# Written half-slot places and chunk lists in the schedule of a fused decoder layer

**Profiler page.** The page is one execution under the profiler, slowest core; times in us unless marked ns, Lnnn a source line. Parts: engine busy times, 40 slices in busy tenths (PEclk is TensorE's granted clock), DMA queues, the critical chain, the costliest instruction groups (busy, mean ns, idle before and its releaser), DMA issues. The chain is left out here.

```text
span 1082.9 us, 23755 instructions
## 1 busy us (share of the span) xinstructions
PE 938.9 (87%) x8545; PEld 542.9 (50%) x8674; DVE 738.9 (68%) x1932; ACT 679.5 (63%) x1371; POOL 394.0 (36%) x551
## 2 busy tenths in 40 slices
PE   2557568999999999999999999999999999997593
PEld 1234335555655565556555655565556544443372
DVE  6022378677877787778777877788778888882353
ACT  1234335777777777776777778767876766676110
POOL 5445432452245324433443244324432210110155
PEclk9579799999999999999999999999999999999697
DMA  6484773376227632673276327641653111121320
GB/s 198 122 266 147 242 232 105 97 236 202 89 90 227 210 102 90 214 221 103 74 230 207 118 66 227 204 132 58 197 191 100 41 54 42 46 80 35 77 80 17
DMA packets 129751, 148.01 MB, mean 137 GB/s; under 512 B 13154, under 2 KB 115147, under 8 KB 127331
## 3 DMA queue, kind: packets, MB, share of 16 engines
q1 hardware_dynamic: 123555, 141.06, 41.6%
q10 hardware_dynamic: 4800, 3.42, 1.0%
q0 software_dynamic: 1280, 2.01, 0.5%
HBM read 91.28 MB, written 55.00 MB: 135 GB/s over the span
## 5 line engine op out<-in xcount | busy, mean ns | idle before, releaser
L911 DVE TENSOR_REDUCE mx<-bank 128x1 f32<-128x512 f32 x768 | 502.1, 686 | 134.1 <-PE bank L1105 107.0
L777 ACT ACTIVATE pr<-bank 128x512 f32<-128x512 f32 x832 | 469.1, 602 | 186.3 <-PE bank L1105 176.3
L1105 PE MATMUL bank<-qs,ks_raw 128*128 128x256 bf16 x1664 | 309.3, 273 | 14.1 <-issue 7.2
L1105 PE MATMUL bank<-ks_raw,qs 128*128 128x512 bf16 (+1 forms) x895 | 262.5, 330 | 16.2 <-DVE mx L911 12.1
L691 POOL TENSOR_TENSOR zp<-zp,smx 128x512 f32<-128x512 f32 x128 | 132.9, 1039 | 288.2 <-DVE smx L958 288.2
L1105 PE MATMUL bank<-pr,vb 128*9 128x256 f32 x3328 | 221.6, 380 | 1.7
L1105 PEld LDWEIGHTS bank<-qs,ks_raw 128*128 128x128 bf16 x1664 | 155.1, 98 | 107.6 <-ACT pr L777 23.6
L1105 PEld LDWEIGHTS bank<-ks_raw,qs 128*128 128x128 bf16 x1024 | 88.8, 97 | 149.9 <-DVE mx L911 113.8
L958 DVE CUSTOM_DVE_ANT_0 zp<-bank,bias_raw 128x256 f32<-128x256 f32 x256 | 97.8, 419 | 94.8 <-PE bank L1105 63.4
L1105 PEld LDWEIGHTS bank<-pr,vb 128*9 128x9 f32 x3328 | 68.9, 90 | 94.7 <-issue 37.9
L818 ACT ACTIVATE pT<-bank 128x512 f32<-128x512 f32 x128 | 76.8, 600 | 31.5 <-PE bank L1161 31.5
(11 more groups left out here) (181 smaller groups left out, 890.5 us busy)
## 6 DMA issues: line engine op xcount, KB each, us to landing
d_rel<-qe SPq DMA_DIRECT2D x128, 256.0 KB, 3.5
bias_raw<-d_rel SPq DMA_DIRECT2D x64, 512.0 KB, 4.6
ks_raw<-d_k SPq DMA_DIRECT2D x96, 300.8 KB
d_k<-kp SPq DMA_DIRECT2D x24, 401.0 KB, 5.2
ctxs<-in_ctx_dram SPq DMA_DIRECT2D x8, 768.0 KB, 5.3
sq<-d_sq SPq DMA_DIRECT2D x32, 144.0 KB
sk<-d_sk SPq DMA_DIRECT2D x96, 48.0 KB
qs<-d_q SPq DMA_DIRECT2D x32, 144.0 KB
```

The costliest lines, as they stand in the source:

```text
L777: nc.scalar.activation(pr[:, n % NPR, :], b_sc[n % 3][:, :], ACT.Exp, scale=SCALE).then_inc(s_ex, 1)
L911: nc.vector.tensor_reduce(mx4[:, h, st, c % NFC:c % NFC + 1], bank[:, 0:CH], AX, ALU.max).then_inc(s_mr, 1)
L1105: return nc.tensor.matmul(dst, lhsT, rhs, start=start, stop=stop, skip_group_check=shared)
```

**Starting point.**

| what | value |
|---|---|
| measured time, median of 3 | 1086.35 us |
| profiled execution: its time, its span | 1085.02 us, 1082.9 us |
| TensorE (PE) busy | 938.9 us, 87% |
| weight loads (PEld) | 542.9 us, 50% |
| VectorE (DVE) busy | 738.9 us, 68% |
| ScalarE (ACT) busy | 679.5 us, 63% |
| GpSimd (POOL) busy | 394.0 us, 36% |
| mean granted TensorE clock | 0.955 |

**Task.**

```python
x = layernorm(x + self_attention(x))          # scores + 2 * relative position term, softmax
x = layernorm(x + cross_attention(x, ctx))    # 256 queries against 1601 context rows, softmax
x = layernorm(x + moe(x))                     # top-1 of 8 experts, capacity 320, d_ff 512
# cross attention, per batch and head
scores = einsum('bhsd,bhtd->bhst', q, k) / sqrt(8)
out    = einsum('bhst,bhtd->bhsd', softmax(scores), v)
# moe: position in the expert by a running count over all tokens; rows past the capacity pass unchanged
```

**Modification.** Every job gets a written place. A place may be a half or a quarter: `at` files it under floor(2j), so the half slot is now written, not cut by count, and the order inside a half is by the written place. Most places are those of before, moved by 0 to 2.5 slots; the scores and transposes of self attention, for instance, sat on whole slots in strides of 2 and now sit on 45.5, 57.75, 59.25 and so on. For quads 4 to 27 of 32 the number of chunks in each of the 13 slots comes from `CHUNKS`, one list for each quad of a batch; the first four and the last four keep the formula. No instruction's work, tile or buffer changes. The loads and stores keep their slots but for a few that follow the queries' places.

```diff
     def at(j, name, b, arg=0):
-        plan.setdefault(j, []).append((name, b, arg))
+        plan.setdefault(math.floor(2 * j), []).append((j, name, b, arg))
+
+    def in_two(j):
+        return [[job[1:] for job in sorted(plan.get(2 * j + i, ()), key=lambda job: job[0])] for i in range(2)]
+
+    def jobs(j):
+        one, two = in_two(j)
+        return one + two
...
+    WHEN = {
+        "ctxT": (11.5, 13, 22, 24),
+        "kp": (13.5, 14.5, 23.5, 25.5),
+        "vp": (55.5, 56.5, 57, 58.75),
+        "qe": (13.5, 15.5, 17.5, 19.5, 22.5, 24, 26, 28.5, 29.5, 35, 35.5, 37.5, 40.5, 42.5, 44.5, 46.5),
+        "sc": (30, 32, 34, 36, 39, 41, 43, 45.5, 48, 50, 52, 54, 57.75, 59.25, 61.25, 63.25),
+        "pt": (33, 35, 37, 39, 42, 44, 46, 48, 51, 53, 55.5, 57.5, 60, 62.5, 64, 66),
+        "pv": (40, 49, 58.25, 67),
+        "so": (50, 68),
+        "xT": (-20.5,),
+        "qk": (-18.5,),
+        "v": (-18,),
...
+        "x2T": (5.5,),
+        "rl": (6,),
+        "rexp": (8,),
+        "choose": (9,),
+        "cum": (10.5,),
+        "place": (11.75,),
+        "mT": (-9, 4, 17, 30),
+        "co": (26.75, 52.75),
+    }
...
-        at(k0 - 20, "xT", b)
-        at(k0 - 19, "qk", b)
-        at(k0 - 19, "qksplit", b)
...
-        for c in range(NCH):
-            at(k0 + (11, 13, 22, 24)[c], "ctxT", b, c)
-            at(k0 + (12, 14, 23, 25)[c], "kp", b, c)
-            at(k0 + (12, 14, 23, 25)[c], "ksplit", b, c)
-            at(k0 + 55 + c, "vp", b, c)
+        for name in ("xT", "qk", "v", "ctxT", "kp", "vp", "qe", "sc", "pt", "pv", "so", "soT", "wp", "norm1", "x1T",
+                     "cq"):
+            for arg, when in enumerate(WHEN[name]):
+                at(k0 + when, name, b, arg)
+                if name in BESIDE:
+                    at(k0 + when, BESIDE[name], b, arg)
...
-            q0 = k0 + QE0 + 9 * g
-            for i in range(QH):
-                at(q0 + 2 * i, "qe", b, g * QH + i)
-                at(q0 + 17 + 2 * i, "sc", b, g * QH + i)
-                at(q0 + 17 + 2 * i, "sub", b, g * QH + i)
-                at(q0 + 20 + 2 * i, "pt", b, g * QH + i)
...
-            at(q0 + 27, "pv", b, g)
...
+    CHUNKS = ((0, 3, 2, 3, 1, 3, 2, 3, 3, 0, 3, 0, 3),
+              (1, 2, 1, 3, 2, 1, 1, 2, 3, 1, 3, 3, 3),
+              (1, 2, 2, 1, 3, 0, 2, 3, 3, 2, 3, 2, 2),
+              (1, 1, 2, 3, 3, 2, 2, 3, 2, 2, 2, 1, 2))
...
             count = max(0, min(3, want, UQ - given), UQ - given - 3 * (TT - 1 - i))
+            if NQ <= q < NQ * (B - 1):
+                count = CHUNKS[q % NQ][i]
...
-        def in_two(j):
-            jobs = plan.get(j, [])
-            mid = (len(jobs) + 1) // 2
-            return jobs[:mid], jobs[mid:]
```

More of the change, by code:

```diff
@@ L1 @@
+import math
 import concourse.bass as bass
@@ L61, in at, with ahead @@
     def at(j, name, b, arg=0):
-        plan.setdefault(j, []).append((name, b, arg))
-    QE0 = 13
-    for b in range(B):
+        plan.setdefault(math.floor(2 * j), []).append((j, name, b, arg))
[4 more added lines that the diff above has]
+        return one + two
+    QE0 = 13
+    WHEN = {
+        "ctxT": (11.5, 13, 22, 24),
[10 rows of a table added]
+        "soT": (69,),
+        "wp": (70,),
+        "norm1": (71.5,),
+        "x1T": (72,),
+        "cq": (73,),
+        "coT": (2,),
+        "xo": (3,),
+        "norm2": (4,),
+        "x2T": (5.5,),
[7 more added lines that the diff above has]
+    }
+    BESIDE = {"qk": "qksplit", "kp": "ksplit", "sc": "sub", "wp": "dev1", "cq": "qsplit"}
+    def ahead(b):
         k0 = SLOTS * b - AHEAD
-        f0 = SLOTS * (b + 1)
         at(k0 - 28, "xload", b)
         at(k0 - 26, "cload", b)
-        at(k0 - 20, "xT", b)
-        at(k0 - 19, "qk", b)
-        at(k0 - 19, "qksplit", b)
+        at(k0 - 14, "sqstore", b)
         if b == 0:
             at(k0 - 19, "fills", b)
-        at(k0 - 18, "v", b)
-        at(k0 - 14, "sqstore", b)
-        if b == 0:
             at(k0 - 14, "estore", b)
@@ L88, in decoder_layer @@
         at(k0 + 28, "kstore", b)
         for g in range(NQ):
-            q0 = k0 + QE0 + 9 * g
-            for i in range(QH):
-                at(q0 + 2 * i, "qe", b, g * QH + i)
-                at(q0 + 17 + 2 * i, "sc", b, g * QH + i)
-                at(q0 + 17 + 2 * i, "sub", b, g * QH + i)
-                at(q0 + 20 + 2 * i, "pt", b, g * QH + i)
-            at(q0 + 3, "relstore", b, 2 * g)
-            at(q0 + 7, "relstore", b, 2 * g + 1)
-            at(q0 + 9, "biasload", b, g)
-            at(q0 + 27, "pv", b, g)
@@ L100, in decoder_layer @@
-            if g % 2:
-                at(q0 + 28, "so", b, g // 2)
+            last = [k0 + when for when in WHEN["qe"][QH * g:QH * (g + 1)]]
+            at(math.floor(last[1]) + 1, "relstore", b, 2 * g)
+            at(math.floor(last[3]) + 1, "relstore", b, 2 * g + 1)
+            at(math.floor(last[3]) + 3, "biasload", b, g)
             at(k0 + 68 + TT * g, "kload", b, g)
             at(k0 + max(79, 69 + TT * g), "qload", b, g)
-            m0 = SLOTS * b + TT * (g + 1) - LEAD
+        at(k0 + math.floor(WHEN["cq"][0]) + 2, "qstore", b)
@@ L105, in decoder_layer @@
+    for b in range(B):
+        ahead(b)
+        f0 = SLOTS * (b + 1)
+        for g in range(NQ):
+            m0 = SLOTS * b + WHEN["mT"][g]
             at(m0, "mT", b, g)
             at(m0, "msplit", b, g)
[L107 to L128, removed]
+            at(math.floor(m0) + 4, "mload", b, g)
+        for i in range(NQ // 2):
+            at(SLOTS * b + WHEN["co"][i], "co", b, i)
@@ L130, in decoder_layer @@
+        for name in ("coT", "xo", "norm2", "x2T", "rl", "rexp", "choose", "cum", "place"):
+            at(f0 + WHEN[name][0], name, b)
+        at(f0 + WHEN["xo"][0], "dev2", b)
+        at(f0 + WHEN["place"][0] + 1, "disp", b)
     for b in range(B - 1):
@@ L138, in decoder_layer @@
     at(SLOTS * (B - 1) + 2 * TT + 1, "wload", B - 1)
-    J0, J1 = min(plan), max(plan) + 1
+    J0, J1 = min(plan) // 2, max(plan) // 2 + 1
     CHUNK = (0.31, 1.0)
@@ L153, in shares @@
     def shares(j):
-        te = sum(SHARES.get(job[0], (0.0, 0.0))[0] for job in plan.get(j, ()))
-        ve = sum(SHARES.get(job[0], (0.0, 0.0))[1] for job in plan.get(j, ()))
+        te = sum(SHARES.get(job[0], (0.0, 0.0))[0] for job in jobs(j))
+        ve = sum(SHARES.get(job[0], (0.0, 0.0))[1] for job in jobs(j))
         if 0 <= j + 1 < STEPS:
@@ L186, in decoder_layer @@
     for j in range(J0, J1):
-        for job in plan.get(j, ()):
+        for job in jobs(j):
             if job[0] in SIDE:
@@ L621, in _ @@
             for j in range(J0, J1):
-                for one in plan.get(j, ()):
+                for one in jobs(j):
                     job(*one)
```

**Forecast.** The prediction took TensorE to bound the steady part. A gain of 10 us less 2 us for the formula quads, with 0 for start and tail, gave 1086.35 - 8 = 1078 us, range 1066 to 1090 us.

**After the run.** Change in run time: -0.94%.

The kernel after takes 1076.26 us (median of 4 runs, 1074.61 to 1077.21) against 1086.64 us (4 runs); the ratio is 0.9906, 95% interval 0.9894 to 0.9917. The profiled execution has a span of 1073.2 us, 9.7 us less than before.

The account below looks back on a forecast made before the run.

Parts of the forecast that it names:

- TensorE sets the pace, at full clock: Steady part: TensorE is busy 709.5 of 739 us at full granted clock, so only its idle time can be regained.
- A third of TensorE's 29.5 us of idle time in 739 us, 10 us: Steady part: the new order takes away a third of TensorE's 29.5 us of idle time, a gain of 10 us.
- a little more may be hidden: Steady part: some more TensorE idle time may be hidden, as a matmul's record covers its pipeline tail; no size given.
- Less 2 us for the eight quads that keep the formula: Quads 0 to 3 and 28 to 31: keeping the formula takes 2 us off the gain, leaving 8 us.
- Start and tail: 0: Start and tail: chains of loads and dependent steps whose order hardly changes, so 0 us.
- The lists do it by sparing slots with a score job, the half slots by parting side jobs: Slots with a self-attention score job get few chunks, those between get three; half-slot places keep two side jobs apart.
- Weight loads wait for the maxima, and that wait falls: Weight loads wait 87.7 us, in 223 waits, for VectorE's maxima to free a chunk bank; the uncovered part stops TensorE.
- Three chunks in a slot make it slower: Rival: three chunks in one slot make TensorE wait more often for the maxima, giving 1095 us; chance of slower 0.19.

Follow-up runs that it names:

- two jobs put back: The kernel after with the first K projection put back from 13.5 to 12 and the running count from 10.5 to 11: 1083.09 us.
- three entries of the plan changed alone: The kernel before with the first K projection moved to slot 11, the running count to slot 10, one chunk from slot 10 to 8: 1090.34 us.

**Why the prediction was right in its time and wrong in its terms.**

**The cause of the outcome.** The kernel became 10 us faster because TensorE, which goes through its list in order and sets the pace, stands still less often at an entry whose bank or operand VectorE or ScalarE has not released. The work is unchanged. (A batch of cross attention is 4 quads of 13 slots; a slot also holds 0 to 3 chunks of the row maxima and side jobs such as self attention of a later batch.) A batch in the repeating part went from 109.83 to 106.68 us, and the halts of TensorE that its records show went from 2.4 to 0.2 us. Between the ends of quads 0 and 23 the run gained 15.9 us. No single entry carries this: 0.4, 0.8, 0.4, 0.5 and 1.3 us come from five stretches of the 52 slots of a batch. The two halves of the change take away different halts. The new chunk lists alone took 1079.74 us (ratio 0.9948) and cut the longest halt to 0.12 us (0.74 us before, until VectorE has the first residual sum ready); the new places alone took 1087.12 us (ratio 1.0006) and removed two others (0.37 and 0.18 us, until ScalarE has emptied a side bank); both together took 1076.26 us (ratio 0.9906).

**TensorE sets the pace, at full clock: right.** These are the lines of one batch before and of one in the new order, the latter from the run in which only batch 0 was prepared at its old places (1075.03 us), whose trace misses no record:

```profile
388.13:497.96 109.83, 105.69 (x1032) 62.16 (x1048) 85.48 (x219) 82.98 (x169) 43.46 (x62) 1.00 0.50 155
```

```profile
388.15:494.83 106.68, 106.45 (x1049) 62.35 (x1048) 85.68 (x219) 81.81 (x169) 43.49 (x62) 1.00 0.50 160
```

In the new order TensorE is busy 106.45 of 106.68 us, at a granted clock of 1.00.

**A third of TensorE's 29.5 us of idle time in 739 us, 10 us: both factors wrong.** The idle time was smaller. In the batch before, 17 of 1048 matmul records are missing, and 1.7 of its 4.14 us of idle time stand where one is missing; 2.4 us are left, which over 739 us makes some 16 us (an estimate), not 29.5. The share was larger: with 0.23 us left after, nine tenths of it went away, not a third. And the gain was larger than all of it: a batch became 3.15 us shorter, 2.2 us of it as idle time that showed and 0.9 us, three tenths, booked as busy. A matmul's record runs on while the next one is not yet there: two 256-column matmuls have a record of 0.38 us but follow each other every 0.22 us. A halt shorter than the 0.16 us between the two numbers leaves no gap, and a longer one shows less than it costs. The prediction's "a little more may be hidden" stood in its text and had no term in its sum. The Trainium skill says so too, in "Perfetto Trace Analysis", section "Identifying the Most-Contended Engine": matmul occupancy is a poor measure of how close to the limit a kernel is, and the kernel's matmul work against the peak and the share of weight loads are to be used instead. This trace agrees: in the two batches above weight loads took 56.6% before and 58.4% after, 3.3% more, where TensorE's share (with the missing records filled in) rose by 2.0%, from 97.8 to 99.8%, and the batch became 2.9% shorter.

**Less 2 us for the eight quads that keep the formula: too little.** The 24 quads with new lists gained 14.7 us (640.9 to 626.2 us). Quads 1 to 3 gained 0.9 us, but quads 28 to 31 lost 2.0 us (75.4 to 77.5 us), where the prediction still saw a small gain from the places.

**Start and tail: 0. Wrong for the start, as far as is known; right behind the last quad.** In the two profiled executions the first quad ended 3.8 us later (204.0 against 200.2 us). With the 2.4 us of the last eight quads, 6.2 of the 15.9 us were lost. The predicted 1078 us came close to 1076.26 us because a gain that was taken half as large as it was (8 against 15.9 us) met a loss that was left out: that part was luck. How large the cost of the start is, one execution each cannot say. With the chunk lists alone, whose order up to quad 0's end is that of before, the first quad ended at 202.0 us, and with one chunk put back, whose order up to there is that of after, at 202.9 us, so 1 to 2 us are the spread from one execution to another. The medians of the timed runs speak for a real cost. If what the traces show behind the first quad is taken off them, the start is longer than before by 3.2 us in the kernel after, 2.9 us with the new places alone, 3.1 us with two jobs put back and 3.3 us with one chunk put back, and 0.9 us shorter with the lists alone (estimates). With batch 0 prepared at its old places 1.8 us are left, with nothing but one K projection per batch moved ahead of the first quad 2.0 us. Which jobs cost it stays open; batch 1's, which also lie there, were not put back. Nothing moved behind the last quad (88.3 us both times).

**The lists do it by sparing slots with a score job, the half slots by parting side jobs: wrong.** The 16 slots of a batch that hold a self-attention score job had 19 of its 104 chunks before and have 21 after, so they are spared less than they were. The number of half slots in which two or more side jobs meet is 14 before and 14 after. In batches 1 to 5 the written lists differ from the formula's in 12 of 52 numbers, by one each. What such a single chunk does depends on what stands beside it: with one chunk put back from slot 8 to slot 10 of a batch the kernel took 1081.36 us, 5.1 us more. The places by themselves gave nothing in the total: 5.0 us less in quads 1 to 23 against 3.6 us more in the start and 2.6 us more in the last eight quads.

**Weight loads wait for the maxima, and that wait falls: right.** It went from 87.7 to 70.9 us.

**Three chunks in a slot make it slower: a true mechanism, at the wrong place.** Where the chunk went back to slot 10, three in one slot halted TensorE for 0.23 and 0.17 us in plain sight. But 19 of a batch's 52 slots still have three chunks (21 before), and the kernel is faster; at the one place tried a third chunk costs, because VectorE has the maxima of the two before it still in hand.

**Why single entries cannot be judged alone.** Moving the first K projection behind the running count, with a chunk fewer in that slot, makes batch slots 11 and 12 0.7 us shorter. Done on the kernel before with nothing else, it made the kernel slower (1090.34 us, ratio 1.0027, interval 1.0003 to 1.005). GpSimd's split of the projection then runs beside VectorE's chain of seven small instructions that places the tokens; one of them, over two elements, took 0.92 us instead of 0.16, the chain 2.31 us instead of 1.09, and TensorE stood for 1.08 us behind the maxima that follow. Slot 13 rose from 2.85 to 4.00 us. The full change also moves that chain ahead of most of the split, and slot 13 keeps its 2.85 us. With the projection and the count put back in the full plan, which took 1083.09 us, the same happened: TensorE stood for 1.09 us and slot 13 took 4.12 us. The 1.22 us by which the chain is longer match the 1.15 us of the slot, but no run took the split away by itself, so that the meeting with GpSimd is the whole of it is read from the traces.

**What to carry to other kernels.**

Where one engine is busy 98% and all engines run written orders, read the gain of a new order from milestones that repeat, such as the start times of one instruction per stage: here they repeated to 0.01 us. Before TensorE's idle time is used as a number, compare its matmul records with its weight loads, since a missing record looks like idle time. And what is left of the idle time is no ceiling of what can be won: here 2.4 us of it stood in a batch that became 3.15 us shorter. Tune places and chunk counts together and measure the whole; an entry that is good in the full plan may cost time alone. Judge the repeating part, the start and the last stages apart, since a plan made for the first can cost the other two.

**What the runs showed of the hardware.**

VectorE's small instructions between SBUF tensors can be held for as long as a GpSimd instruction runs. With three entries of the plan changed alone, `koff` (2 elements per partition) took 0.92 us from 422.39, when GpSimd's subtraction ran from 422.35 for 0.95 us; both end at 423.3 us. In the kernel after, where the two didn't meet, it took 0.16 us:

```profile
414.69 0.16 DVE L1042 TENSOR_SCALAR koff<-kept 128x2 f32<-128x2 f32 x1
```

A reduction was not held, even between SBUF tensors. With the K projection and the running count put back, `pos` started 0.42 us behind a subtraction of GpSimd and took its 0.17 us, and the addition behind it was held until the subtraction ended (415.81 + 0.94 = 416.75, 416.31 + 0.46 = 416.77):

```profile
415.81 0.94 POOL L466 TENSOR_TENSOR rest<-k,kp 128x400 f32<-128x400 f32 x1
```

```profile
416.23 0.17 DVE L1035 TENSOR_REDUCE pos<-cum 128x2 f32<-128x16 f32 x1
416.31 0.46 DVE L1036 TENSOR_TENSOR acc<-acc,ohb 128x8 bf16<-128x8 bf16 x1
```

The large maxima, which read a PSUM bank, kept their mean of 686 ns before and after. The Trainium skill, "SBUF — State Buffer", section "Who interferes with whom", gives the rule: a VectorE instruction with two SBUF inputs, or in a mode that uses two ports, meets GpSimd on a shared port pair, whoever starts first holds it for the whole instruction, and a reduction never takes part. This case's traces agree as far as they go: `acc` has two SBUF inputs, `koff` has one (that it ran in a mode with two ports no trace shows), both started behind GpSimd's instruction, and the reductions kept their time. The other direction, GpSimd held by VectorE, no run here shows.
